# Holding back more output products and moving the query squares in an eight-core transformer kernel

**Profiler page.** One profiled execution on the slowest core, in us unless ns is written; L12 is line 12 of the kernel. 1 busy time (PEld: TensorE's weight loads), 2 busy tenths in 40 slices (PEclk: granted clock), 3 DMA queues, 4 the chain that ended last, 5 costly groups with the idle time before them and its releaser, 6 DMA issues.

```text
span 317.8 us, 5441 instructions; the slowest of 8 cores (316.7 to 317.8 us)
## 1 busy us (share of the span) xinstructions
PE 312.0 (98%) x1989; PEld 279.7 (88%) x1989; DVE 229.6 (72%) x410; ACT 215.6 (68%) x374; POOL 151.3 (48%) x113
## 2 busy tenths in 40 slices
PE   8999999999999999999999999999999989999996
PEld 8888899989989989888889999998888888898995
DVE  3698678655754654967998778888998567966764
ACT  3586776775775774668968686787767647956630
POOL 1347783296198297381644362633433643363410
PEclk9999999999999999999999999999999999999999
DMA  5833326746526538241240412213200425566601
GB/s 150 219 120 88 124 76 195 214 118 184 169 106 190 154 108 209 75 142 56 69 139 2 132 64 71 79 56 132 68 0 0 143 73 189 169 226 174 207 18 66
DMA packets 11456, 37.92 MB, mean 119 GB/s; under 512 B 1547, under 2 KB 1803, under 8 KB 11430
## 3 DMA queue, kind: packets, MB, share of 16 engines
q1 hardware_dynamic: 11286, 37.32, 38.5%
q10 hardware_dynamic: 144, 0.26, 0.3%
HBM read 37.05 MB, written 0.52 MB: 118 GB/s over the span
## 4 chain that ended last, share of the span: by engine, by line
PE 93%; DVE 4%; ACT 1%; issue 1%; POOL 0%
PE PS L138 20%; PE PS L140 19%; PE PS L139 19%; PE PS L391 13%; PE PS L1370 5%; PE PS L1396 2%; PE PS L439 2%; PE PS L1397 2%; PE PS L1399 2%; PE PS L1196 2%; PE PS L1286 2%; PE PS L1231 1%; DVE XN L1061 1%; PE PS L359 1%; PE PS L1205 1%; PE PS L1349 1%
## 5 line engine op out<-in xcount | busy, mean ns | idle before, releaser
L306 POOL TENSOR_TENSOR W_lo<-RAW,W_hi 128x1024 fp32r<-128x1024 f32 x36 | 87.4, 2430 | 66.6 <-ACT W_hi L297 65.1
L297 ACT ACTIVATE W_hi<-RAW 128x1024 fp32r<-128x1024 f32 x66 | 69.7, 1060 | 12.2 <-PE PS L140 7.0
L138 PE MATMUL PS<-XTh,W_hi 128*128 128x256 f32 x200 | 56.9, 285 | 0.1
L139 PE MATMUL PS<-XTl,W_hi 128*128 128x256 f32 x200 | 56.6, 283 | 0.0
L140 PE MATMUL PS<-XTh,W_lo 128*128 128x256 f32 x200 | 56.6, 283 | 0.0
L306 DVE TENSOR_TENSOR W_lo<-RAW,W_hi 128x1024 fp32r<-128x1024 f32 x30 | 41.2, 1380 | 13.5 <-ACT W_hi L297 13.0
L138 PEld LDWEIGHTS PS<-XTh,W_hi 128*128 128x128 f32 x200 | 38.3, 191 | 1.1 <-DVE XTl L375 0.5
L139 PEld LDWEIGHTS PS<-XTl,W_hi 128*128 128x128 f32 x200 | 38.3, 192 | 0.6
L140 PEld LDWEIGHTS PS<-XTh,W_lo 128*128 128x128 f32 x200 | 38.3, 192 | 0.0
L391 PE MATMUL PS<-W_hi,CTX_OR_PROBS 128*128 128x512 f32 x124 | 33.7, 396 | 0.0
L491 POOL TENSOR_TENSOR RK<-SSK,NHALF 128x4 f32<-128x4 f32 x16 | 20.2, 1265 | 24.1 <-DVE SSK L476 24.1
(11 more groups left out here) (189 smaller groups left out, 794.3 us busy)
## 6 DMA issues: line engine op xcount, KB each, us to landing
RAW<-wb SPq DMA_DIRECT2D x24, 512.0 KB, 3.7
RAW<-wd SPq DMA_DIRECT2D x20, 512.0 KB, 3.7
RAW<-wc SPq DMA_DIRECT2D x16, 512.0 KB, 3.5
RAW<-wkv SPq DMA_DIRECT2D x7, 512.0 KB, 5.2
RAW<-wkv SPq DMA_DIRECT2D x2, 256.0 KB, 3.1
X<-x SPq DMA_DIRECT2D x2, 256.0 KB, 6.8
RAW<-ctx_t ACTq DMA_DIRECT2D x1, 256.0 KB, 4.0
RAW<-wa SPq DMA_DIRECT2D x1, 256.0 KB, 3.8
```

Of the source, the lines that this page charges most:

```text
L138: nc.tensor.matmul(out, a_hi, b_hi, start=first, stop=False)
L139: nc.tensor.matmul(out, a_hi, b_lo, start=False, stop=False)
L297: nc.scalar.activation(W_hi[:, i % RING, :], RAW[:, slot, :], ACT.Copy).then_inc(w_hi, 1)
L306: ops.tensor_tensor(W_lo[:, i % RING, :], RAW[:, raw_of(i)[0], :], f32(W_hi[:, i % RING, :]), ALU.subtract).then_inc(w_lo[LO_ON_VECTOR[i]], 1)
```

**Timings so far.**

| what | value |
|---|---|
| measured times, 3 runs | 319.17, 337.27 and 337.60 us (median 337.27) |
| profiled execution | 319.57 us, span 317.8 us |
| spans of the 8 cores | 316.7 to 317.8 us |
| PE (TensorE matmul) busy | 312.0 us, 98% of the span, x1989 |
| DVE (VectorE) busy | 229.6 us, 72% |
| ACT (ScalarE) busy | 215.6 us, 68% |
| POOL (GpSimd) busy | 151.3 us, 48% |
| chain that ended last, by engine | PE 93%, DVE 4%, ACT 1%, issue 1% |
| granted TensorE clock | 0.999 to 1.0 on all cores |

**Computes.**

```python
q = (layernorm(x) @ Wq).reshape(B, Sq, 16, 128)      # Wq 512 x 2048
k = (ctx @ Wk).reshape(B, Skv, 16, 128)
v = (ctx @ Wv).reshape(B, Skv, 16, 128)
q, k = rmsnorm(q, gq), rmsnorm(k, gk)
attn = softmax(einsum("bqhd,bkhd->bhqk", q, k) / sqrt(128))
out = einsum("bhqk,bkhd->bqhd", attn, v).reshape(B, Sq, 2048)
x = x + tanh(g_xattn[1]) * (out @ Wo)                # Wo 2048 x 512
```

**Patch.** Of token tile 1 the products of heads 6 and 7 are held back to head 13 as well, and those behind them move on: (8, 1) and (9, 1) to head 14, (10, 1) to the start of head 15, (13, 1) behind the loop. The output weights of heads 8 to 11, that is the tiles ("Wo", 4) and ("Wo", 5), no longer take a ring slot; they are kept in the storage of the values of heads 4 to 7, which is free after head 7. The tile ("Wo", 4) is split in head 8 and no more in head 7. On ScalarE the square of the queries of token tile 1 stands behind both exponentials and the split of the queries, no more between the exponentials; on VectorE the low part of the queries stands ahead of the sum of those squares.

```diff
--- before.py
+++ after.py
@@ -82,15 +82,19 @@
 
 
 OUT_FIRST = {h: [(h - 1, t) for t in range(T)] for h in range(1, H)}
-for _h, _late in ((9, []), (10, []), (11, []), (12, []), (13, [(8, 1), (9, 1)]), (14, [(10, 1)]), (15, [(11, 1)])):
-    OUT_FIRST[_h] = [(_h - 1, 0)] + _late
-OUT_EARLY, OUT_LAST = [(13, 1)], [(12, 1), (15, 0), (14, 1), (15, 1)]
+for _h in range(7, H):
+    OUT_FIRST[_h] = [(_h - 1, 0)]
+OUT_FIRST[13] += [(6, 1), (7, 1)]
+OUT_FIRST[14] += [(8, 1), (9, 1)]
+OUT_FIRST[15] += [(11, 1)]
+OUT_EARLY, OUT_LAST = [(10, 1)], [(12, 1), (15, 0), (13, 1), (14, 1), (15, 1)]
 OUT_ORDER = [x for h in range(1, H - 1) for x in OUT_FIRST[h]] + OUT_EARLY + OUT_FIRST[H - 1] + OUT_LAST
 
 QUERY_LEAD = 3
 
 FIRST_RELEASES = {h: [("Wq", h // 2 + 1)] for h in range(1, 12, 2)}
-SECOND_RELEASES = {h: [("Wo", h // 2 - 1)] for h in range(3, 10, 2)}
+SECOND_RELEASES = {h: [("Wo", h // 2 - 1)] for h in (3, 5, 9)}
+FIRST_RELEASES[8] = [("Wo", 2)]
 FIRST_RELEASES[14], SECOND_RELEASES[14] = [("Wo", 4)], [("Wq", 7)]
 SECOND_RELEASES[15] = [("Wo", 5)]
 
@@ -104,6 +108,16 @@
 SWIGLU_TILES = [(x[0], x[1]) for x in SWIGLU_ORDER if x[0] in "gud" or (x[0] in ("K", "V") and x[2] == 3)]
 TILES = [("V", 0), ("V", 1), ("K", 0)] + [x for x in SWIGLU_TILES if x != ("K", 0)] + [("V", 2), ("Wq", 0), ("V", 3)] + ATTENTION_TILES + EXPERT_TILES
 TILE_AT = {tile: i for i, tile in enumerate(TILES)}
+HELD = [("Wo", 4), ("Wo", 5)]
+
+
+def slot_before(i):
+
+    i -= RING
+    while TILES[i] in HELD:
+        i -= RING
+    return TILES[i]
+
 
 LO_ON_VECTOR = [tile[0] in ("g", "d", "w2") and tile != ("g", 0) or tile in (("V", 1), ("K", 1), ("K", 2), ("V", 2), ("u", 1)) for tile in TILES]
 
@@ -212,6 +226,9 @@
         FIRST_W = [V012[:, 0, k].rearrange("p c n -> p (c n)")[:, 0:DC * FIRST_COLS].rearrange("p (c n) -> p c n", c=DC)
                    for k in range(2)]
 
+        HELD_W = [[V012[:, 1, k].rearrange("p c n -> p (c n)")[:, n * TILE:(n + 1) * TILE] for k in range(2)]
+                  for n in range(len(HELD))]
+
         def keys(h):
             return KT[:, 2 * S * h:2 * S * h + S], KT[:, 2 * S * h + S:2 * S * (h + 1)]
 
@@ -277,6 +294,8 @@
         def parts(tile):
             if tile == ("w1", 0):
                 return FIRST_W[0], FIRST_W[1]
+            if tile in HELD:
+                return HELD_W[HELD.index(tile)]
             slot = TILE_AT[tile] % RING
             return W_hi[:, slot, :], W_lo[:, slot, :]
 
@@ -288,13 +307,15 @@
 
             slot, loads = raw_of(i)
             act.wait_ge(raw_ld[slot], 16 * loads)
-            if i >= RING:
-                act.wait_ge(*tile_done(TILES[i - RING]))
+            if TILES[i] in HELD:
+                act.wait_ge(pv_mm, 8)
+            elif i >= RING:
+                act.wait_ge(*tile_done(slot_before(i)))
             if TILES[i] == ("w1", 0):
                 nc.scalar.activation(FIRST_W[0][:, :, 0:GCOLS], RAW[:, slot, :].rearrange("p (c n) -> p c n", c=DC),
                                      ACT.Copy).then_inc(w_hi, 1)
             else:
-                nc.scalar.activation(W_hi[:, i % RING, :], RAW[:, slot, :], ACT.Copy).then_inc(w_hi, 1)
+                nc.scalar.activation(parts(TILES[i])[0], RAW[:, slot, :], ACT.Copy).then_inc(w_hi, 1)
 
         def tile_lo(eng, ops, i):
 
@@ -303,7 +324,8 @@
                 ops.tensor_tensor(FIRST_W[1][:, :, 0:GCOLS], RAW[:, raw_of(i)[0], :].rearrange("p (c n) -> p c n", c=DC),
                                   f32(FIRST_W[0][:, :, 0:GCOLS]), ALU.subtract).then_inc(w_lo[LO_ON_VECTOR[i]], 1)
             else:
-                ops.tensor_tensor(W_lo[:, i % RING, :], RAW[:, raw_of(i)[0], :], f32(W_hi[:, i % RING, :]),
+                hi, lo = parts(TILES[i])
+                ops.tensor_tensor(lo, RAW[:, raw_of(i)[0], :], f32(hi),
                                   ALU.subtract).then_inc(w_lo[LO_ON_VECTOR[i]], 1)
 
         def lo_after(eng, ops, tile):
@@ -826,7 +848,6 @@
                         exps(h + 1, 0)
                     if 0 < h < H - QUERY_LEAD and h % 2 == 0:
                         copy_queries((h + QUERY_LEAD) // 2, 1)
-                        square_queries((h + QUERY_LEAD) // 2, 1)
                     if h + 1 < H:
                         exps(h + 1, 1)
                     if h == 0:
@@ -840,6 +861,7 @@
                         tile_after(act, tile)
                     if h and h % 2 == 0 and h + 2 < H:
                         split_queries(h // 2 + 1)
+                        square_queries(h // 2 + 1, 1)
                     if h == 0:
                         tile_after(act, ("V", 3))
                     if h == 8:
@@ -1095,10 +1117,10 @@
                         normalise(h + 1)
                     if h == 0:
                         queries_lo(1)
+                    if h and h % 2 == 0 and h + 2 < H:
+                        queries_lo(h // 2 + 1)
                     if h + QUERY_LEAD < H:
                         query_sums((h + QUERY_LEAD) // 2, (h + 1) % 2)
-                    if h and h % 2 == 0 and h + 2 < H:
-                        queries_lo(h // 2 + 1)
                     if h == 8:
                         dve.wait_ge(gate_hi, 1)
                         nc.vector.tensor_tensor(GWl, GATE_RAW[:, :, :], f32(GWh), ALU.subtract).then_inc(gate_lo, 1)
```

**Estimate beforehand.** The prediction took TensorE to bound the kernel, with only short stalls to win. Terms of -0.7, -0.15, +0.1 and -0.35 us summed to -1.1 us from about 319.3 us, giving 318.2 us, between 316.9 and 319.6.

**Effect.** Run time stayed within half a per cent, down by 0.36%.

The changed kernel takes 0.9964 of the time before (95% interval 0.9953 to 0.9975): 0.36% faster, "the same" by the 2% bound. Those runs took 318.11 to 318.81 us with the change (median 318.46) and 319.03 to 319.71 us before (median 319.5). Over all 16 runs of each the medians are 336.2 us with the change and 328.44 us before.

What follows compares the result with a forecast made beforehand.

Steps and rivals of the forecast that it cites:

- The sum: Whole kernel: the four terms together give -1.1 us from about 319.3 us, so 318.2 us.
- The range: Whole kernel: time between 316.9 and 319.6 us for runs like the profiled one; chance 0.97 of staying within 2%.
- The square: Attention heads 11 and 13: query square behind both ScalarE exponentials removes TensorE's wait for normalised probabilities, about -0.7 us.
- Filler for heads 14 and 15: Attention heads 14 and 15: stalls of about 0.1 us each, head 14 gets one more filler product; -0.15 us.
- Thinned heads 7 and 8: Attention heads 7 and 8: each loses one product and becomes as thin as heads 9 to 12; +0.1 us.
- The end of the loop: Last output products: one more product lets VectorE finish tile 0's statistics in time, so normalisation comes earlier; about -0.35 us.
- The storage: Output weights: two tiles no longer using the ring only loosen it; their ScalarE and VectorE work stays; no term.
- The way to the other side: Thinner heads 7, 8 and later square delay query norms, each even head stalls TensorE 0.4 us, tail unchanged: 320.5 us.

**Why the forecast held on the sum and where it did not.**

The main cause of the gain is an order of queues. In heads 11 and 13 of the attention stage, where TensorE is the busiest engine (98% of the whole span), the stretch from the transposes of the probabilities to the next scores took 1.19 us, 0.4 us too long. It did so because VectorE had waited 0.40 us for ScalarE's second exponential, which stood behind a 0.42 us square that nobody needed yet. The kernel before with only that square moved behind both exponentials, and on VectorE the low part of the queries moved ahead of the sum of the squares, took 0.9977 of the time (0.9967 to 0.9987), and its attention loop went from 104.0 to 103.35 us. The whole change has 0.9964 (0.9953 to 0.9975): 104.0 to 103.26 us in the loop, and the gap between the output products and the second expert from 6.93 to 6.39 us. The loop gave 0.74 us and the gap 0.54 us.

- **The sum.** The forecast was -1.1 us, to 318.2 us for a run like the profiled one. Such runs have a median of 318.46 us, 1.05 us under the 319.5 of before, and 0.36% of 319.5 is 1.15 us. That lies inside the forecast range of 316.9 to 319.6 us. The interval of the ratio leaves room for 0.8 to 1.5 us, and the two stretches of the trace add up to 1.28 us, so the close agreement of the sum is in part luck: one term was 0.19 us short, and the reason given for another covered only about half of its stall.
- **The range, the step that failed.** The median over all 16 runs is 336.2 us, 16.6 us above the upper end of 319.6. The forecast drew its range around 318.2 us alone and gave no room to longer times, although two of the three times at hand, 337.27 and 337.60 us, already lay above it. The change did not bring these times: the kernel before had them too, with medians of 328.44 us over one set of 16 runs and 319.69 us over another of 31. What sets how many runs are long stays open.
- **The square, forecast -0.7 us.** The size was about right, the reason only in part. With the square moved as told above, 0.64 us went from the loop. The two stalls were 0.39 and 0.41 us; 0.18 us of that came back as longer transposes in heads 12 and 14 (0.85 to 0.93, 0.91 to 1.01 us). The forecast put all of a stall down to the transposes' wait for the normalised probabilities. In head 13 that was 0.22 us, from 0.98 us between the first and the last transpose to 0.76. The other 0.18 us was the scores' wait for the low part of the queries, which VectorE ended at 235.57 us with the scores at 235.62. So the new order on VectorE also bears on the result, and neither order was run alone. By an estimate from the timeline of before, the low part ahead of the sum of the squares would have started 0.33 us earlier, which by itself ends the 0.18 us wait and leaves the 0.22. By an estimate from the changed kernel, where the square ends at 231.46 us, the sum of the squares (0.33 us until the next start) and then the low part (0.68 us) would end at 232.47, still ahead of the scores at 232.57. So the new order on ScalarE could end both waits alone. With both orders put back in the changed kernel the loop was 104.2 us, so beside thinned heads the same move is worth 0.96 us.
- **Filler for heads 14 and 15, forecast -0.15 us.** Right in size, half right in place. Head 15's transposes fell from 0.95 to 0.79 us. Head 14's did not fall (0.91 to 1.00), though its loop turn has one product more: that filler stands behind the transposes and helps the turn after it, which the forecast overlooked.
- **Thinned heads 7 and 8, forecast +0.1 us.** Right on the condition that the square is away. Head 8's transposes rose by 0.14 us. Without the move of the square head 9 rose from 0.79 to 1.19 us as well, and the loop was 0.2 us longer than before. Held products and filler together, with the square moved, took the loop from 103.35 to 103.26 us, so -0.1 us where -0.05 was forecast.
- **The end of the loop, forecast -0.35 us.** Right in place, too small: the gap fell by 0.54 us. The term counted only VectorE's late start on the residual of token tile 1. That start came 0.84 us after the start of the last product, and 0.44 us in the changed kernel, so 0.40 us. The normalisation behind it also waited for GpSimd's inverse root of tile 0, which ended at 254.62 us with the normalisation at 254.65. It started 0.77 us behind the start of the residual and 0.67 us in the changed kernel, so another 0.10 us. Together the normalisation came 0.50 us earlier against the last product (1.61 to 1.11 us). With the output product of head 13, tile 1, put ahead of that of head 15, tile 0, only one product was left between the last one of tile 0 and the end. The gap was then 6.94 us again, TensorE idled 0.51 us, and the kernel took 0.9973 (0.9963 to 0.9983).
- **The storage, forecast as nothing.** Right: with it alone the kernel took 1.0004 (0.9995 to 1.0014) with a loop of 103.98 us. By the program it only lets products wait for their weights that would otherwise block a ring slot; the held products were not run without it.
- **The way to the other side** (thin heads and late query norms stall every even head by 0.4 us) did not come about. Heads 12 and 14 became 0.08 and 0.10 us longer, and the loop is still shorter.

The Trainium skill, page "Perfetto Trace Analysis", section "Optimization Strategy", says to find the gaps on the engine that one works on, see which instruction updates the awaited semaphore, and make that dependency start sooner or end faster. The traces here agree, one engine further back: TensorE's own timeline notes no idle time there, only 1.19 us in place of 0.79 us up to the scores. The 0.40 us idle in front of VectorE's reciprocal named ScalarE as releaser, and what stood in front of that release was the 0.42 us square, on an engine busy for 68% of the span.

**What to carry to other kernels.**

On an engine with slack, look at the order of its queue and not at its load: work that no one needs yet goes behind the instruction that the critical engine's chain waits for. Moving it also moves whatever depends on it: here the sum of the squares went behind the low part of the queries, and 0.18 of the 0.40 us hung on that low part.

Holding filler back pays at the place where a dependent chain starts. One product more between the last one of tile 0 and the end was worth 0.54 us in the gap, and 0.40 us net of what the same place costs the loop. It costs where the filler is taken from: 0.14 us in head 8, and 0.4 us more in head 9 as long as the square stood between the exponentials. The two parts of such a change are priced together, as 0.64 us alone became 0.96 us beside the thinned heads.

**What the runs showed that was not expected.**

Removing a 0.4 us stall of TensorE lengthened the next head's transposes by 0.08 to 0.10 us. A likely reason, not shown here, is that the partner engines have less time to get ahead when TensorE no longer pauses.

The one-column inverse root on GpSimd takes 0.57 to 0.58 us, and on a chain between two VectorE instructions it counts: before, it ended at 254.62 us, at the same time as a full 128 x 512 residual of 0.74 us beside it.

One more product ahead of the last head's product for tile 0, instead of behind it, shortened the loop by 0.14 us while it lengthened the gap by 0.55. So the order behind the loop has two waits that pull against each other.
